# Attention scores on half the rows of TensorE's array, keys kept in two copies

### Which function is being tuned?

```python
q = q * cos + _rotate_half(q) * sin
k = k * cos + _rotate_half(k) * sin
scores = jnp.einsum('bhqd,bhkd->bhqk', q, k) / math.sqrt(hd)
scores = jnp.where(causal[None, None], -jnp.inf, scores)
attn = jax.nn.softmax(scores, axis=-1)
attn_out = jnp.einsum('bhqk,bhkd->bhqd', attn, v)
```

### What was edited?

The zero-filled key arrays go from one per head to two: one holds the even heads' rows, the other the odd heads', each filled by one copy of 128 rows that multiplies with a 0/1 column `parity`. A score matmul takes rows 0 to 63 for heads 0 and 1, rows 64 to 127 for heads 2 and 3. The mask is built anew for 64 rows, as two matmuls of 64 rows each. The U items of a chunk take the heads in the order 2, 3, 0, 1, and X stands after two S items in place of three.

```diff
-MAXIMA = [(s, i, c, h) for s in range(NS) for c in range(s + 1) for i in range(SUP) for h in range(G)]
+UH = (2, 3, 0, 1)
+MAXIMA = [(s, i, c, h) for s in range(NS) for c in range(s + 1) for i in range(SUP) for h in UH]
...
-        scores[3:3] = [x for x in m if x[0] == "X"]
+        scores[2:2] = [x for x in m if x[0] == "X"]
...
+def rows_of(h):
+
+    return slice(h // 2 * HALF, (h // 2 + 1) * HALF)
...
-        kz = sba("kz", [P, G, S], F32R)
+        kz = sba("kz", [P, 2, S], F32R)
...
-            pool.memset(kz[:].bitcast(F32), 0.0).then_inc(consts, 1)
...
-                            for h in range(G):
-                                rows = slice(h * R, (h + 1) * R)
-                                last = act.activation(kz[rows, h, c * W:(c + 1) * W], tp[rows, :], ACT.Copy)
+                            for k in range(2):
+                                last = act.activation(kz[:, k, c * W:(c + 1) * W], tp, ACT.Identity, scale=parity[:, k:k + 1])
...
-                        for h in range(G):
-                            rows = slice(h * R, (h + 1) * R)
-                            last = v.tensor_copy(kz[rows, h, c * W:(c + 1) * W], tp[rows, :])
+                        for k in range(2):
+                            last = v.tensor_scalar(kz[:, k, c * W:(c + 1) * W], tp, parity[:, k:k + 1], None, ALU.mult)
...
-                        q = qT[s % 2][:, i * P:(i + 1) * P]
+                        q = qT[s % 2][rows_of(h), i * P:(i + 1) * P]
                         bank = smax[BANK[m]]
                         if c < s:
-                            pe.matmul(bank, q, kz[:, h, c * W:(c + 1) * W], start=True, stop=True).then_inc(mx_full, 1)
+                            pe.matmul(bank, q, kz[rows_of(h), h % 2, c * W:(c + 1) * W], start=True, stop=True).then_inc(mx_full, 1)
                         else:
                             wide = (i + 1) * P
-                            pe.matmul(bank[:, 0:wide], q, kz[:, h, c * W:c * W + wide], start=True, stop=False)
-                            pe.matmul(bank[:, wide - P:wide], identb[:], maskb[:], start=False, stop=True).then_inc(mx_full, 1)
+                            pe.matmul(bank[:, 0:wide], q, kz[rows_of(h), h % 2, c * W:c * W + wide], start=True, stop=False)
+                            pe.matmul(bank[:, wide - P:wide], identb[rows_of(h), 0, :], maskb[rows_of(h), 0, :], start=False, stop=False)
+                            pe.matmul(bank[:, wide - HALF:wide], identb[rows_of(h), 1, :], maskb[rows_of(h), 1, HALF:P], start=False, stop=True).then_inc(mx_full, 1)
...
-                        pe.matmul(sT[BANK[k]][:, 0:W - off], kz[:, h, b * P:(b + 1) * P], qmT[QM[s]][:, off:W],
+                        pe.matmul(sT[BANK[k]][:, 0:W - off], kz[rows_of(h), h % 2, b * P:(b + 1) * P], qmT[QM[s]][rows_of(h), off:W],
                                   start=True, stop=True).then_inc(st_full, 1)
```

More of the change, by code:

```diff
@@ L48 @@
 NEG = -1e30
+HALF = 2 * R
 NPS = 4
@@ L126, in first_of @@
     def first_of(s, c=0):
-        return min(p for p, us in maxima.items() if ("U", (s, 0, c, 0)) in us)
+        return min(p for p, us in maxima.items() if ("U", (s, 0, c, UH[0])) in us)
     for s in range(NS):
@@ L249, in build @@
         ident = sb("ident", [P, P])
-        identb = sb("identb", [P, P], BF16)
-        maskb = sb("maskb", [P, P], BF16)
+        identb = sb("identb", [P, 2, P], BF16)
+        maskb = sb("maskb", [P, 2, P], BF16)
+        parity = sb("parity", [P, 2])
         wqkv_sb = sb("wqkv_sb", [P, 3 * D])
@@ L333, in build @@
         consts = sem("consts")
+        par_ready = sem("par_ready")
         dve = sem("dve")
@@ L414, in _ @@
             pool.wait_ge(consts, 4)
[L415 to L419, removed]
+            pool.affine_select(out=ident[:], in_=ident[:], compare_op=ALU.not_equal, fill=1.0, base=0,
                                pattern=[[-1, P]], channel_multiplier=1).then_inc(consts, 1)
@@ L427, in _ @@
             pool.memset(vg[:, :, :, HD + 1:R], 0.0).then_inc(consts, 1)
+            for half in range(2):
+                rows = slice(half * HALF, (half + 1) * HALF)
+                pool.wait_ge(consts, 11 + 2 * half)
+                pool.affine_select(out=identb[rows], in_=identb[rows], compare_op=ALU.not_equal, fill=1.0, base=0,
+                                   pattern=[[HALF, 2], [-1, P]], channel_multiplier=1).then_inc(consts, 1)
+                pool.affine_select(out=maskb[rows], in_=maskb[rows], compare_op=ALU.is_ge, fill=NEG, base=0,
+                                   pattern=[[HALF, 2], [-1, P]], channel_multiplier=1).then_inc(consts, 1)
+            pool.wait_ge(consts, 15)
             pool.wait_ge(var_ready, 1)
@@ L472, in attention @@
                                            pattern=[[0, G], [1, P]], channel_multiplier=-1).then_inc(masked, 1)
-            pool.wait_ge(consts, 14)
+            pool.wait_ge(consts, 15)
             pool.wait_ge(ld_c, 16 * 4)
@@ L549, in _ @@
             act.wait_ge(ld_w, 16 * 10)
+            act.wait_ge(par_ready, 2 * G)
             act.wait_ge(shift_ready, 1)
@@ L694, in normed @@
                 last.then_inc(done, 1)
+            for h in range(G):
+                for k in range(2):
+                    v.memset(parity[h * R:(h + 1) * R, k:k + 1], 1.0 if h % 2 == k else 0.0).then_inc(par_ready, 1)
             for t in range(T):
@@ L699, in _ @@
                 v.bn_stats(stats[:, t, :], x_in[:, t, :]).then_inc(st_done, 1)
+            v.wait_ge(par_ready, 2 * G)
             v.wait_ge(st_done, T)
@@ L757, in attention @@
                         width = W if c < s else (i + 1) * P
-                        if i == h == c == 0 and (s >= 2 or nxt):
+                        if i == c == 0 and h == UH[0] and (s >= 2 or nxt):
                             v.wait_ge(max_ready, count(n, "M", -1))
@@ L935, in _ @@
                 pe.sem_inc(c, 1)
-            pe.wait_ge(consts, 8)
+            pe.wait_ge(consts, 5)
             pe.wait_ge(ld_w, 16 * 10)
@@ L1000, in attention @@
                         m = MAXIMA.index(args)
-                        if i == h == 0 and c in (0, s):
+                        if i == 0 and h == UH[0] and c in (0, s):
                             pe.wait_ge(at_free, count(n, "turn", 1))
@@ L1038, in _ @@
             pe.wait_ge(v_read, NS * 2 + 2)
+            pe.wait_ge(consts, 15)
             pre = list(tally(PRE))
```

### What did one profiled run look like?

One profiled execution on the slowest core, in us unless ns is written; L12 is line 12 of the kernel. 1 busy time (PEld: TensorE's weight loads), 2 busy tenths in 40 slices (PEclk: granted clock), 3 DMA queues, 4 the chain that ended last, 5 costly groups with the idle time before them and its releaser, 6 DMA issues.

```text
span 931.5 us, 15983 instructions
## 1 busy us (share of the span) xinstructions
PE 853.5 (92%) x4432; PEld 514.4 (55%) x4432; DVE 655.7 (70%) x1268; ACT 544.5 (58%) x1071; POOL 206.7 (22%) x291
## 2 busy tenths in 40 slices
PE   2658999999999999999999999888699999999997
PEld 1335555455555455454555554356577677676675
DVE  2999887387785577683778872146877777777776
ACT  2302766766576767576667668633355555655653
POOL 7362020102111001201010101176702212112112
PEclk9769999999999999999999999979599999999999
DMA  4000000000000000000000000032000000000001
GB/s 98 1 0 1 1 1 2 1 1 2 3 2 1 1 1 1 4 1 1 2 1 1 1 1 1 1 117 70 23 1 1 0 0 0 0 0 0 0 0 45
DMA packets 15048, 9.06 MB, mean 10 GB/s; under 512 B 4128, under 2 KB 14848, under 8 KB 14976
## 3 DMA queue, kind: packets, MB, share of 16 engines
q1 hardware_dynamic: 12768, 7.39, 2.9%
q10 hardware_dynamic: 2208, 0.80, 0.4%
HBM read 7.14 MB, written 1.05 MB: 9 GB/s over the span
## 4 chain that ended last, share of the span: by engine, by line
PE 77%; DVE 10%; issue 6%; ACT 4%; POOL 1%; DMA 1%; DVEq 1%; SPq 0%; ACTq 0%; POOLq 0%
PE ps L1022 15%; PE ps L970 14%; PE ps L1009 9%; PE ps L1135 8%; PE ps L1012 6%; PE ps L1104 5%; PE ps L1106 5%; PE ps L1105 5%; DVE mpart L762 3%; PE ps L996 3%; PE ps L1013 2%; PE ps L1062 2%; ACT probs L610 2%; PE ps L1125 2%; ACT kz L599 1%
## 5 line engine op out<-in xcount | busy, mean ns | idle before, releaser
L762 DVE TENSOR_REDUCE mpart<-ps 128x1 f32<-128x512 f32 (+3 forms) x640 | 355.1, 605 | 84.5 <-PE ps L1009 43.1
L610 ACT ACTIVATE probs<-ps 128x512 f32<-128x512 f32 (+3 forms) x640 | 302.3, 542 | 146.0 <-PE ps L1022 144.4
L1022 PE MATMUL ps<-qmT,kz 128*128 128x512 f32 (+3 forms) x640 | 245.2, 408 | 15.0 <-ACT probs L610 7.8
L1022 PEld LDWEIGHTS ps<-qmT,kz 128*128 128x128 f32 x640 | 118.3, 191 | 86.0 <-ACT probs L610 69.4
L1009 PE MATMUL ps<-kz,qT 128*128 128x512 f32 x384 | 161.8, 426 | 2.2 <-DVE mpart L762 0.7
L970 PE MATMUL ps<-probs,vg 128*32 128x512 f32 (+3 forms) x1280 | 149.9, 541 | 1.3 <-ACT probs L610 1.1
L471 POOL TENSOR_SCALAR_AFFINE_SELECT probs<-probs 128x512 f32<-128x512 f32 x64 | 40.6, 635 | 351.0 <-ACT probs L610 351.0
L1009 PEld LDWEIGHTS ps<-kz,qT 128*128 128x128 f32 x384 | 72.1, 188 | 70.1 <-DVE mpart L762 60.2
L900 DVE TENSOR_TENSOR h_lo<-hexp,h_hi 128x512 fp32r<-128x512 f32 (+1 forms) x108 | 89.1, 828 | 26.5 <-ACT h_hi L639 26.5
L651 ACT ACTIVATE gate<-ps 128x512 f32<-128x512 f32 (+1 forms) x108 | 63.8, 594 | 61.1 <-PE ps L1106 61.1
L917 DVE TENSOR_TENSOR hexp<-gate,ps 128x512 f32<-128x512 f32 (+1 forms) x108 | 74.2, 687 | 34.9 <-PE ps L1106 20.2
(11 more groups left out here) (141 smaller groups left out, 885.3 us busy)
## 6 DMA issues: line engine op xcount, KB each, us to landing
wgu<-in_L_ffn_Wg SPq DMA_DIRECT2D x9, 176.0 KB, 2.3
wgu<-in_L_ffn_Wu SPq DMA_DIRECT2D x9, 176.0 KB, 2.5
wdn<-in_L_ffn_Wd SPq DMA_DIRECT2D x9, 128.0 KB, 2.5
x_in<-in_L_attn_x SPq DMA_DIRECT2D x4, 256.0 KB, 4.4
out<-attn SPq DMA_DIRECT2D x4, 256.0 KB, 2.5
w_sb<-in_L_attn_W ACTq DMA_DIRECT2D x2, 256.0 KB, 4.9
wdn<-in_L_ffn_Wd SPq DMA_DIRECT2D x9, 48.0 KB, 2.6
wqkv_sb<-in_L_attn_Wqkv ACTq DMA_DIRECT2D x1, 192.0 KB, 3.4
```

Of the source, the lines that this page charges most:

```text
L610: act.activation(probs[k % NPS][:, h, off:W], sT[BANK[k * G + h]][:, 0:W - off], ACT.Exp, scale=SCALE).then_inc(exp_done, 1)
L762: v.tensor_reduce(out=mpart[s % 2][:, i, h, c:c + 1], in_=smax[BANK[MAXIMA.index(args)]][:, 0:width], axis=AX, op=ALU.max).then_inc(mx_fre ...
L1022: pe.matmul(sT[BANK[k]][:, 0:W - off], kz[:, h, b * P:(b + 1) * P], qmT[QM[s]][:, off:W], start=True, stop=True).then_inc(st_full, 1)
```

### How long did it take before?

| | |
|---|---|
| time, median of three | 936.16 us |
| span of the profiled execution | 931.5 us |
| TensorE (PE) busy | 853.5 us (92%), 4432 matmuls |
| TensorE weight loads (PEld) | 514.4 us (55%) |
| VectorE (DVE) busy | 655.7 us (70%) |
| ScalarE (ACT) busy | 544.5 us (58%) |
| GpSimd (POOL) busy | 206.7 us (22%) |
| S matmuls, line 1022 | x640, 245.2 us |
| U matmuls off the diagonal, line 1009 | x384, 161.8 us |
| U matmuls on the diagonal, line 1012 | x256, 88.9 us |
| mask matmuls, line 1013 | x256, 60.7 us |
| maxima on VectorE, line 762 | x640, 355.1 us |
| exponentials on ScalarE, line 610 | x640, 302.3 us |

### What happened to the run time?

The edit hardly moved the run time (+0.44%).

The changed kernel takes 943.0 us (median of 20 executions, 934.9 to 971.3) against 934.8 us for the kernel before (20 executions, 931.4 to 939.0). The ratio is 1.0044, interval 1.0025 to 1.0063: slower by some 0.4%, where 862 us was forecast. Every ratio here leaves out executions that took over 1.5% longer than the fastest of the same kernel (9 of the 20 of the changed kernel, none of the 20 before), which is why it can be smaller than the medians suggest.

A forecast was written before the change was run, and what follows sets the result against it. The prediction took TensorE to bound attention at 2.95 us a step, then VectorE at 2.46: some 85 us gained, 13 us lost to masks, about 10 us from copies, less bubbles; stage 510 to about 435 us, whole 862 us, range 828 to 902.

The forecast's parts named there:

- the step gives back about 0.5 of 2.95 us, 17% of 510 us, some 85 us: Attention stage: with paired scores VectorE becomes the bound at 2.46 us a step, saving some 85 us.
- halves of the rows overlap too: Attention scores: matmuls on different row halves run side by side, as value products already do on four column strips.
- TensorE sets the pace, busy 490 of 510 us: Attention stage, about 100 to 610 us: TensorE bounds it; VectorE and ScalarE are busy only 344 and 350 us.
- a full step has four maxima, 2.46 us of VectorE: Attention step: four scores for maxima and four for exponentials; 2.95 us on TensorE, 2.46 on VectorE, 2.06 on ScalarE.
- a paired step takes 4 x 0.235 + 1.07 = 2.0 us of TensorE: Attention step: eight scores in four pairs plus the value product take 2.0 us of TensorE, before the change 2.95 us.
- Drains around the change from row halves to column strips: Attention on TensorE, in the counter-case only: these drains and the extra mask matmuls together cost 15 us.
- The second mask matmul, forecast at 0.05 us: Attention's 256 diagonal blocks: each gets a second mask matmul, estimated at 0.05 us pipelined, 13 us in all.
- The rest of the kernel was not to change: Outside the attention stage: no change in time expected.
- The merged key copies were to bring 10 us: Copies of transposed keys, two of 128 rows for four of 32: return about 10 us of ScalarE and VectorE.
- waits on the banks: Attention stage: waits on three banks a side leave bubbles in all three engines; no size of its own given.
- The strongest way to the other side: Attention: halves gain nothing, extra masks and drains cost 15 us, about 951 us; slower by over 0.5% had chance 0.07.

### Why was the prediction wrong?

The change stores keys twice, so that score matmuls need 64 rows of TensorE's array and neighbours can run side by side. The forecast was 862 us (828 to 902); the measured ratio is 1.0044 (1.0025 to 1.0063). The main cause of the outcome: the half rows give back little and cost as much in TensorE's clock. The kernel with everything of the change but the half rows (scores and masks on 128 rows, merged key copies and new order kept) took 928.9 us, ratio 0.9940 (0.9919 to 0.9961): the half rows made the change a loss. Against that kernel, in the profiled executions, the changed one is 14.9 us later at the tenth step of attention (141.6 us against 126.7), where its clock stays at 1.2 GHz until 125 us in place of 67, and 8.5 us faster over the next 140 steps (447.0 us against 455.5).

The step that failed is "the step gives back about 0.5 of 2.95 us, 17% of 510 us, some 85 us". Its parts, and the others of the prediction:

- That halves of the rows overlap too: right. Scores in different halves can start 0 to 10 ns apart.
- That TensorE sets the pace, busy 490 of 510 us: read too much into the busy time. Busy time of pipelined matmuls (0.40 us each, one started every 0.235 us) fills the gaps between them. In four steps with 19 maxima VectorE was busy 11.55 of 12.04 us before the change; in three steps without maxima ScalarE was busy 6.86 of 6.96 us.
- That a full step has four maxima, 2.46 us of VectorE: wrong size, and it carried the sum. The maxima are not spread evenly: 12 of 40 steps have five, 3.08 us of VectorE in steps of 3.31 us, and 5 have none. The forecast noted that four to five maxima meet one step, and still took 17% of all 510 us. With the maxima shortened to 64 columns, these four steps fell from 12.04 to 11.79 us in the kernel before and from 12.22 to 10.85 us in the changed one: in the kernel before TensorE and VectorE were level within 0.3 us, and relieving either alone was worth little. Measured over a turn of 40 steps: 130.1 us in place of 133.4 us, 2.5%.
- That a paired step takes 4 x 0.235 + 1.07 = 2.0 us of TensorE, a saving of nearly 1 us: too large as well. With the maxima short in both kernels, four steps took 10.85 us in place of 11.79, 0.24 us saved a step; with the exponentials short too the changed kernel took 9.46 us, 2.37 us a step, where the same terms give 2.1 us with these 19 maxima. The sum pairs every score. By the order of the program 121 of 320 scores in a turn follow one of the same half, and of 715 scores that directly follow another in the profile 143 start less than 20 ns behind it.
- Three steps without maxima took 7.46 us in place of 6.96 us. That is the rest of the change and not the halves: with all rows full they took 7.45 us.
- Drains around the change from row halves to column strips stood only in the case for the other side, and not in the expected sum. From a product of probabilities and values (on column strips) to the next score the trace has 996 ns in both kernels, so behind it nothing was added. The cost lies elsewhere: from the start of four full-row transposes to the next score the distance grew from 354 ns to 586 ns (medians at full clock); a turn has 16 such groups, which by that is 3.7 us of TensorE a turn, an estimate that no run isolates. The Trainium skill, page "TensorEngine Tiling (Array Packing)", section Key Properties, says that a change of tiling mode drains TensorE; the trace agrees, with these 0.23 us and with the 0.18 us a diagonal score that mixing forms cost when scores were put back on 128 rows and masks left on 64.
- The second mask matmul, forecast at 0.05 us, starts 66 ns behind the first. The size was about right.
- The rest of the kernel was not to change, and TensorE's clock had no term: it was put at nothing, and it is the other half of the outcome. In the changed kernel's profile the clock stays at 1.2 GHz from 50 to 125 us, where the kernel before has 2.4 GHz from 68 us. The changed kernel is 12.1 us later than it at the tenth step, and wins 10.1 us in the 140 steps behind it. With nothing but the opening (the maxima and first steps ahead of the loop) at half rows, masks included, the kernel before kept the low clock until 110 us and took 940.7 us, ratio 1.0059 (1.0035 to 1.0083). With the opening alone back at full rows, the changed kernel had its clock at 66 us, but lost it for 13.7 us in three of the four turns of the loop and took 946.6 us, ratio 1.0125 (1.0093 to 1.0158). From 60 to 110 us TensorE was busy 49.12 of 50 us at granted clock 0.50 in the changed kernel, and 45.57 of 50 us at 0.92 before, so a fuller TensorE in the profile did not bring the clock back. The Trainium skill, page "TensorE: Matmul & The Clock Gate", Part 1, says that the default state is the throttled one and that activity releases it; the kernel before agrees, with clock 0.54 at 3.04 of 10 us busy (50 to 60 us) and 1.00 at 8.43 of 10 us (70 to 80 us), and by the busy time of the profile the changed kernel does not, with 0.50 at 9.17 of 10 us (70 to 80 us).
- The merged key copies were to bring 10 us. Together with the new order they brought 5.8 us (928.9 against 934.7); in the profiled executions 3.9 us, of which 2.8 us lie ahead of the tenth step.
- The sum: the terms that have a price (85 less 13, and 10 more) give 82 us, the forecast takes 74. The 8 us between stand for waits on the banks, without a working.

The strongest way to the other side was named as no overlap plus mask and drains, 951 us. The time landed near there, but the halves do overlap; that the figure came near is luck.

What stays open: why half-row work loses the clock in some turns and executions and keeps it in others (the mean clock of 20 executions of the changed kernel lay between 0.889, at 971.3 us, and 0.939, at 935.5 us; executions of the kernel before had 0.958 to 0.970), and what bounds the steps once maxima and exponentials are both short (9.46 us for the four steps). The profile of the changed kernel is of its fastest execution, whose mean clock of 0.935 is above that of most others, so most of them lost more to the clock than it shows.

### What carries over to other kernels?

Before relieving the engine with the highest busy share, take single steps of the trace and lay every engine's time for that step beside the step: two engines within a few per cent of each other mean that relieving one gives only the difference. Matmuls on fewer rows cost the clock here, in a stretch where it had just fallen; look at the granted clock of the stretch in the new profile first. And keep one row form within an accumulation group, and as few changes of form as possible: those measured here cost 0.09 to 0.23 us each.

### What did the runs show of the hardware?

- In the opening of this kernel the clock was at 1.2 GHz for 61 us with half-row matmuls and for 17 us with full-row ones in the same order, at 47.39 and 45.57 of 50 us busy (60 to 110 us).
- With full rows, and one form in each score, dips of the clock in the loop lasted 3.4 to 6.8 us in the profiled executions; with half rows in the loop 3.4 to 34 us (the longest with the maxima short).
- Of neighbouring scores in different halves of the rows, the closest start 0 to 10 ns apart; behind four full-row transposes a half-row score starts after 586 ns, a full-row one after 354 ns.
- A score and its masks with one change of row form and back cost some 0.18 us more at full clock, and full-row scores with half-row masks brought the whole kernel to 1003.7 us, worse than all rows full (928.9 us) or all rows half (943.0 us).
